# Output stores of twenty blocks in three slots, in place of sixteen blocks in four

**Profiler page.** One profiled execution on the slowest core, in us unless ns is written; L12 is line 12 of the kernel. 1 busy time (PEld: TensorE's weight loads), 2 busy tenths in 40 slices (PEclk: granted clock), 3 DMA queues, 4 the chain that ended last, 5 costly groups with the idle time before them and its releaser, 6 DMA issues.

```text
span 1320.1 us, 9159 instructions
## 1 busy us (share of the span) xinstructions
PE 1042.1 (79%) x4096; PEld 365.7 (28%) x4096; DVE 1155.3 (88%) x640; POOL 0.2 (0%) x4
## 2 busy tenths in 40 slices
PE   5998878787887788888688878888787887788780
PEld 2332222222222233222222222222222222232230
DVE  5999989998898898989799989899898998899890
POOL 0000000000000000000000000000000000000000
PEclk9999989998899988999899999999999999999995
DMA  9999999999999999999999999999999999999996
GB/s 398 432 430 427 430 437 429 433 424 424 434 430 437 420 429 433 430 428 426 424 432 430 433 423 429 433 433 430 426 427 431 433 433 425 430 429 431 433 433 302
DMA packets 21354, 562.37 MB, mean 426 GB/s; under 512 B 2371, under 2 KB 2371, under 8 KB 3395
## 3 DMA queue, kind: packets, MB, share of 16 engines
q1 hardware_dynamic: 17856, 520.10, 91.8%
q10 hardware_dynamic: 3459, 41.68, 7.5%
HBM read 41.68 MB, written 520.09 MB: 426 GB/s over the span
## 4 chain that ended last, share of the span: by engine, by line
DMA 62%; DVE 31%; PE 4%; issue 1%; DVEq 0%; ACTq 0%
DMA out_laid<-store_ring 58%; DVE store_ring L208 28%; PE products L248 4%; DMA x_t<-in_x 3%; DVE store_ring L216 3%; DMA w_t<-in_w 1%; DVEq L126 0%; ACTq L176 0%; DVEq L194 0%; DVEq L221 0%
## 5 line engine op out<-in xcount | busy, mean ns | idle before, releaser
L248 PE MATMUL products<-x_t,w_t 64*128 64x512 f32 x4096 | 1042.1, 630 | 245.7 <-DVE store_ring L208 213.5
L208 DVE TENSOR_TENSOR store_ring<-products,x_t 128x2048 f32<-128x2048 f32 (+1 forms) x512 | 1070.1, 2150 | 132.9 <-DMA out_laid<-store_ring 88.9
L248 PEld LDWEIGHTS products<-x_t,w_t 64*128 64x128 f32 x4096 | 365.7, 191 | 921.2 <-DVE store_ring L208 602.9
L216 DVE TENSOR_TENSOR store_ring<-products,x_t 64x512 f32<-64x512 f32 x128 | 87.8, 686 | 1.9
L272 POOL MEMSET const-bfloat16-1.0<- 128x1 bf16 x1 | 0.1, 102 | 0.0
L272 POOL MEMSET const-uint8-127<- 128x1 uint8 x1 | 0.1, 101 | 0.0
L272 POOL MEMSET const-float32-0.0<- 128x1 f32 x1 | 0.1, 99 | 0.2 <-issue 0.2
L272 POOL MEMSET const-float32-1.0<- 128x1 f32 x1 | 0.1, 98 | 0.0
## 6 DMA issues: line engine op xcount, KB each, us to landing
out_laid<-store_ring SPq DMA_DIRECT2D x124, 4096.0 KB, 30.4
x_t<-in_x ACTq DMA_DIRECT2D x15, 2048.0 KB, 19.8
w_t<-in_w ACTq DMA_DIRECT2D x8, 992.0 KB, 20.6
x_t<-in_x ACTq DMA_DIRECT2D x1, 1088.0 KB
x_t<-in_x ACTq DMA_DIRECT2D x1, 960.0 KB
```

Of the source, the lines that this page charges most:

```text
L208: return nc.vector.tensor_tensor(store_ring[:, at:at + banks * COLS].rearrange("p (q b) -> p q b", q=banks), products[:, slot, :banks * CO ...
L216: last = nc.vector.tensor_tensor(store_ring[half(h), at:at + COLS], products[half(h), slot, (2 + h) * COLS:(3 + h) * COLS], x_t[half(h), m ...
L248: last = nc.tensor.matmul(products[:, slot, bank * COLS:(bank + 1) * COLS], w_t[half(h), at:at + P], x_t[half(h), sender // 2, :], start=T ...
```

**Timings so far.**

| what | value |
|---|---|
| time, median of 3 runs | 1322.4 us (1322.4 to 1322.52) |
| the profiled execution's own time | 1321.94 us |
| its span | 1320.1 us |
| TensorE busy (matmul) | 1042.1 us, 79% of the span |
| VectorE busy | 1155.3 us, 88% |
| DMA, mean rate over the span | 426 GB/s |
| DMA packets | 21354, 562.37 MB |
| VectorE waiting for stores | 88.9 us, 77 times, longest 3.9 us |

**Reference program.**

```python
xi = x[:, IDX_I, :]          # (4096, 496, 64)
xj = x[:, IDX_J, :]
out = jnp.einsum('bpd,ped->bpe', xi, W) * xj
```

**Change tried.** The ring has three slots of 20 blocks (60 in all) in place of four of 16 (64). 1984 blocks make 99 stores of 20 blocks, with rows of 40 KB, and a last store of 4 blocks, with rows of 8 KB; there were 124 stores of 16. The output in DRAM is flat, each store's region being contiguous, and the host puts it in order.

```diff
-STORE_BLOCKS = 16
+STORE_BLOCKS = 20
...
-    STORE_SLOTS = 4
-    STORES = out_dram.shape[0]
-    assert STORES * STORE_BLOCKS == TILES * BLOCKS
+    STORE_SLOTS = 3
+    ALL_BLOCKS = TILES * BLOCKS
+    STORES = -(-ALL_BLOCKS // STORE_BLOCKS)
...
             for s in range(STORES):
                 slot = s % STORE_SLOTS
-                sp.wait_ge(step_done, steps_of_blocks((s + 1) * STORE_BLOCKS))
+                first, end = s * STORE_BLOCKS, min((s + 1) * STORE_BLOCKS, ALL_BLOCKS)
+                sp.wait_ge(step_done, steps_of_blocks(end))
                 at = slot * STORE_BLOCKS * COLS
-                sp.dma_start(out_dram[s], store_ring[:, at:at + STORE_BLOCKS * COLS]).then_inc(stored[slot], 16)
+                sp.dma_start(out_dram[first * P * COLS:end * P * COLS].rearrange("(p c) -> p c", p=P),
+                             store_ring[:, at:at + (end - first) * COLS]).then_inc(stored[slot], 16)
```

More of the change, by code:

```diff
@@ L275 @@
             for name, a in arrays.items()]
-    args.append(nc.dram_tensor("out_laid", (tiles * BLOCKS // STORE_BLOCKS, P, STORE_BLOCKS * COLS),
+    args.append(nc.dram_tensor("out_laid", (tiles * BLOCKS * P * COLS,),
                                _mybir.dt.from_np(_np.dtype("float32")), kind="ExternalOutput").ap())
@@ L279 @@
     r = _run(nc, [arrays], core_ids=[0])
-    laid = _np.asarray(r.results[0]["out_laid"]).reshape(-1, 2, DIM, STORE_BLOCKS, COLS) \
-        .transpose(0, 3, 1, 2, 4).reshape(tiles, PAIRS, DIM, COLS)
+    laid = _np.asarray(r.results[0]["out_laid"])
+    blocks = _np.empty((tiles * BLOCKS, P, COLS), laid.dtype)
+    for first in range(0, len(blocks), STORE_BLOCKS):
+        store = blocks[first:first + STORE_BLOCKS]
+        store[...] = laid[first * P * COLS:(first + len(store)) * P * COLS].reshape(P, len(store), COLS) \
+            .transpose(1, 0, 2)
     out = _np.empty((batch, PAIRS, DIM), laid.dtype)
-    out[:, PAIR_ORDER, :] = laid.transpose(0, 3, 1, 2).reshape(batch, PAIRS, DIM)
+    out[:, PAIR_ORDER, :] = blocks.reshape(tiles, PAIRS, DIM, COLS).transpose(0, 3, 1, 2).reshape(batch, PAIRS, DIM)
     return out
```

**Predicted.** The prediction took the sixteen DMA engines as the bound, stores 91.8% and loads 7.5% of their span. 3456 fewer packets x 15 ns / 16 = 3.2 us, so 1322.4 - 3.2 = 1319.2 us, range 1314.5 to 1324.0.

**Effect.** The kernel needs nearly the same time, 0.16% more.

| | before | changed |
|---|---|---|
| median | 1322.49 us (22 runs) | 1324.56 us (22 runs) |
| lowest to highest | 1322.19 to 1322.82 | 1322.37 to 1326.97 |
| profiled execution, span | 1321.94, 1320.1 us | 1324.55, 1322.7 us |
| VectorE waiting for stores | 88.9 us, 77 times | 98.6 us, 61 times |

The ratio is 1.0016, 95% interval 1.001 to 1.0022: 2.1 us slower, and the times, which lay within 0.6 us, now spread over 4.6 us. The fastest changed run is level with the kernel before.

The account below looks back on a forecast made before the run.

Parts of the forecast that it names:

- the price of a packet: DMA queues: busy shares solved for 15 ns a packet (10 to 20); 3456 fewer packets save 3.2 us.
- a few us either way: End of the kernel: engines end unevenly, 0.86 then 0.17 busy; longer rows may shift that by a few us.
- The rival that was half right: Three-slot ring: longer packets delay x loads, queues dry 1 us at eight tiles' ends, about 1327 us; slower 0.15.
- The later first store: Start: first store leaves one step (2.2 us) later, while first loads still fill the engines; no effect expected.
- the count of packets: Stores: one hundred stores make 14400 packets in place of 17856, 3456 fewer.
- the small last store: End: VectorE done by 1290, queues drain another 28 us; smaller last store moves no bytes away from there.

**Why the prediction was wrong.**

The forecast was 1319.2 us, 3.2 us faster, in a range of 1314.5 to 1324.0; measured were 1324.56 us, 2.1 us slower. That is within 0.2% of the kernel before, a case that was given a chance of 0.35, but outside the range, and what was forecast to save time saved none.

**The main cause.** The kernel ends when its last DMA engine ends, and the larger stores took away the room in which an earlier tuning worked. One x load, in mid-run, goes out as 68 and 60 rows; this cut takes four rows off one slow DMA engine and puts thirteen more on each of four others. With 16 blocks to a store the cut is worth 1.9 us (1324.40 us with all loads whole, 1322.47 with the cut); with 20 it is worth nothing (1324.48 whole, 1324.56 cut). With all loads whole the two store sizes are level, each time being known to about 1 us. Followed packet by packet, one profiled execution of each kernel shows where the 1.9 us went. With 16 blocks the slow engine ends last, at 1319.2 us (1321.7 with whole loads), and the four that got more rows end at 1314.7 to 1317.5 us. With 20 blocks the slow engine is relieved just as well (1319.6 us, 1321.5 with whole loads), but two of the four end after it, at 1321.8 and 1322.0 us. Their store rows took 1214 to 1217 us in all, where those four had needed 1209 to 1211 us with rows of 32 KB.

**The step that failed first: the price of a packet, and who pays it.** The forecast solved the busy shares of the profile for 15 ns a packet, shared the saving out over all sixteen engines, and put all 3.2 us on the bounding path. A usual packet costs at most 9 ns (1213 ns for 32 KB, 1514 for 40, so 301 for each 8 KB), which makes 3456 x 9 / 16 = 1.9 us at most. And the mean of the engines does not set the end. One engine is slower than the rest: with whole loads its 32 KB rows took 1233.8 ns in the mean and its 40 KB rows 1541.4 ns, which is 38.56 and 38.53 ns per KB; its stores took 1223.9 and 1223.3 us. It saved 0.6 us. The uneven end in the profile before (a DMA share of 0.86 and then 0.17) was seen and put down to "a few us either way"; it was the sign that one engine, not the sum of bytes, bounds the kernel. The Trainium skill ("DMA: Bandwidth & Descriptors", section "Latency and other measured facts") says that two of the sixteen engines are usually slower than the others. The traces here agree in part: one engine's rows are slow, and no second one's, and the packet records do not number it.

**What the cut does.** 2371 completions stand in the trace before, 1984 of them (124 x 16) for stores; the other 387 are 23 x 16 and 19, so the two parts of the cut load ran on 19 engines' shares in all, not 32. Followed packet by packet, four engines have 141 x rows, one 120, and the rest, the slow one among them, 124 in place of 128. The same Trainium skill page (section "Why a DMA increments its semaphore by 16 and not by 1") states that a transfer runs on the largest number up to 16 that divides its rows, which is 4 for 68 and 15 for 60; the trace agrees with its 19. Four rows of 611 ns are 2.4 us off the slow engine; in the profiles it ended 2.5 us earlier, and 1.9 us were measured on the medians. Thirteen rows more are 7.9 us on each of the four others: that is the room which the cut needs.

**The rival that was half right.** The forecast named the danger: fewer stores behind a slot, longer packets beside the x loads, queues that run dry. It came, but at one place and not at each of eight tiles. The cut load took 48.58 us in place of 42.84, TensorE waited 8.2 us in place of 4.9, VectorE stood still for 9.6 us, and the next store of twenty blocks left 29.2 us after the last; the DMA share fell to 0.72, 0.61 and 0.40 from 665 to 671 us. With 16 blocks in four slots even a store held back for 14 us left the share at 0.99, and the time at 1322.39 us. That this dry stretch made the loss is not shown. The engines that ended last, the four with more rows, had packets all through it, and the slow engine paused for 0.1 us. In the kernel before, with one store held until the share was 0.28, the time was 1323.51 us, 1.0 us more; but there the slow engine itself ran dry, for 2.9 us in the run that was profiled.

**What held.** The later first store left no gap (DMA shares of 1.02 and 1.06 from 20 to 40 us), and the count of packets was right. Whether the small last store changed the end was not tried.

**What stays open.** Why the 40 KB rows took longer on the four engines with more x rows than the 32 KB rows had, byte for byte, is not shown, nor whether the dry stretch has an indirect part in it. The ends of the engines come from one profiled execution of each kernel, while the changed kernel's times spread from 1322.37 to 1326.97 us. With the cut moved to the start, 20 blocks were 5.0 us behind 16, with a stop of VectorE for the weights that was 3.1 us longer; with half of the weights put ahead of it they were 5.1 us behind, and the cause was not found. Depth of the ring and length of the rows were not tried apart.

**What to carry to other kernels.**

Where DMA is busy to the end, look at how the engines end, not at their mean: a saving counts only if the last engine has it, and a share that falls from 0.86 to 0.17 over 20 us says that few engines are left. Longer rows promised little here, where a packet's fixed cost was under 1% of it (at most 9 ns in 1213), while a larger store lets finished work wait longer for a full slot when the producer stops. A tuning that moves work from the slowest engine to others lasts only while those others have room. So a change of one transfer size should be tried with and without the other tunings of the same queues: here the two together were worth less than one alone.

**What the runs showed of the hardware that was not expected.**

- One DMA engine took 1233.8 ns in the mean for a 32 KB store row (whole loads), where fourteen others took 1217 to 1221. Its rows fell to the usual 1213 ns when the compute engines had ended, and not when the other DMA engines had: VectorE ended at 1292.6 us, the slow rows with it, and all sixteen DMA engines had packets until 1306.9 us. With 40 KB rows it was the same (VectorE to 1297.6 us, no slow row after 1300 us, all sixteen busy until 1312.9 us). What in the running program slows this one engine is not shown.
- Transfers cut over few engines ran at half rate beside the weight loads: with the cut at the start, 16 KB rows took 1233 to 1242 ns in the median from 10 to 30 us (611 elsewhere) and weight rows 616 from 20 to 30 us (300 elsewhere), at a DMA share of 0.98 and 193 GB/s. In mid-run, beside stores, the same cut's rows took 611 ns. A DMA share near 1 did not say that DMA ran at its rate.
- Whole 2 MB x loads took 19.8 us beside 32 KB store rows and 22.5 us beside 40 KB ones (medians of issue to landing).
